# ScalarE's copy of the transposed maxima ahead of the fourth tile's square, in the steps of a gated cross-attention and ternary feed-forward kernel

### Which function is being tuned?

```python
def xattn(x, ctx):                      # x: (8, 1024, 512), ctx: (8, 64, 256)
    q, k, v = x @ Wq + bq, ctx @ Wk + bk, ctx @ Wv + bv      # split into 16 heads of 32
    p = softmax(einsum('bhqd,bhkd->bhqk', q, k) / sqrt(32), axis=-1)
    return einsum('bhqk,bhkd->bhqd', p, v) @ Wo + bo         # heads joined again
def ffn(x):
    scale = max(act_scale, 1e-5)
    x_dq = clip(round(x / scale), -127, 127) * scale
    return x_dq @ (ternary_weight - 1).T + bias
x = x + tanh(g_xattn[0]) * xattn(layernorm(x), ctx_512)
x = x + tanh(g_ffn[0]) * ffn(layernorm(x))
```

### What was edited?

In steps 1 to 14 ScalarE's fixed order becomes `scaled_norm2` of tile 0, copy of the maxima, square of tile 3, `scaled_norm2` of tile 1, where the square stood before the copy. Nothing else is moved; the loop's conditions are only rewritten to give that order. The prologue and the last group keep theirs.

```diff
                     if t < 2 and has(s + 2):
                         normalise(s + 2, slot, t + 2)
                         high_xn(s + 2, t + 2)
-                    if t != T - 2 and has(s - 1):
-                        deviation2(s - 1, 1 - slot, min(t + 1, T - 1))
-                    if t == T - 2:
-                        scaled_norm2(s - 1, 1 - slot, 0)
-                if has(s):
-                    max_rows(s)
+                    if t < T - 2:
+                        deviation2(s - 1, 1 - slot, t + 1)
+                scaled_norm2(s - 1, 1 - slot, 0)
+                max_rows(s)
+                deviation2(s - 1, 1 - slot, T - 1)
                 scaled_norm2(s - 1, 1 - slot, 1)
                 high_qT(s + 1, 0)
                 probabilities(s, 0)
```

### Where does the old version spend its time?

How to read it: one execution, slowest core, us unless ns; L and a number is a source line. 1 busy time by engine, 2 the same in 40 slices (tenths; PEclk the granted TensorE clock), 3 DMA queues, 4 the chain that set the end, 5 groups by cost and what they waited for, 6 DMA issues and landing times.

```text
span 616.3 us, 12086 instructions
## 1 busy us (share of the span) xinstructions
PE 560.8 (91%) x4547; PEld 275.2 (45%) x4576; DVE 485.6 (79%) x945; ACT 400.9 (65%) x618; POOL 423.1 (69%) x349
## 2 busy tenths in 40 slices
PE   2889799999989999999999999999989999996994
PEld 1334445454444545454454545444444545443541
DVE  5978668879687887879696887879796885848485
ACT  3767685775957485776848486776847577281751
POOL 4686559577594949678685949678684958465774
PEclk9899999999999999999999999999999999999997
DMA  8962772867669393876759392885749374634215
GB/s 309 271 176 74 120 206 52 248 103 194 152 127 225 63 269 63 258 108 178 163 105 248 60 274 61 256 112 162 181 65 278 62 211 65 171 59 120 71 34 170
DMA packets 176008, 94.37 MB, mean 153 GB/s; under 512 B 166608, under 2 KB 167120, under 8 KB 170064
## 3 DMA queue, kind: packets, MB, share of 16 engines
q1 hardware_dynamic: 175952, 93.61, 62.3%
HBM read 38.80 MB, written 16.78 MB: 90 GB/s over the span
## 4 chain that ended last, share of the span: by engine, by line
PE 58%; DVE 18%; ACT 8%; issue 6%; DMA 5%; POOL 3%; SPq 1%; DVEq 0%; ACTq 0%; POOLq 0%
PE ps_proj L366 38%; PE ps_score L427 9%; DVE res L898 4%; PE ps_proj L500 4%; DVE nmax L891 3%; DMA attT<-att_hilo 3%; DVE res L928 3%; PE ps_score L399 2%; DVE att_hilo L957 2%; POOL res L1208 2%; DVE a L914 2%; ACT y L696 2%; ACT attT L654 1%; ACT nmaxT L654 1%; PE ps_tr L366 1%
## 5 line engine op out<-in xcount | busy, mean ns | idle before, releaser
L366 PE MATMUL ps_proj<-wo_hi,attT 128*128 128x512 f16 x512 | 163.3, 380 | 7.0 <-DMA attT<-att_hilo 4.7
L366 PE MATMUL ps_proj<-xnT,wq_hi 128*128 128x512 f16 x512 | 153.9, 383 | 3.1 <-DMA xnT<-xn_hilo 3.1
L1197 POOL TENSOR_TENSOR pT_lo<-p,pT_hi 128x1024 f16<-128x1024 f32 x48 | 101.8, 2134 | 52.9 <-ACT pT_hi L691 52.9
L1186 POOL TENSOR_TENSOR xn_hilo<-xn,xn_hilo 128x512 f16<-128x512 f32 x64 | 76.4, 1204 | 38.5 <-ACT xn_hilo L654 38.5
L366 PE MATMUL ps_proj<-xnT,wq_lo 128*128 128x512 f16 x256 | 97.6, 381 | 0.0
L366 PE MATMUL ps_proj<-wo_lo,attT 128*128 128x512 f16 x256 | 97.0, 379 | 0.0
L1208 POOL TENSOR_TENSOR res<-res,bias_b 128x512 f32<-128x512 f32 x64 | 79.5, 1271 | 19.9 <-DVE pT_lo L875 19.5
L891 DVE TENSOR_REDUCE nmax<-ps_score 128x16 bf16<-128x1024 f32 x64 | 76.5, 1219 | 13.2 <-PE ps_score L399 13.1
L366 PEld LDWEIGHTS ps_proj<-wo_hi,attT 128*128 128x128 f16 x512 | 49.9, 98 | 72.7 <-issue 8.2
L1204 POOL TENSOR_TENSOR res<-res,bo_b 128x512 f32<-128x512 f32 x64 | 80.3, 1285 | 0.0
L366 PEld LDWEIGHTS ps_proj<-xnT,wq_hi 128*128 128x128 f16 x512 | 47.2, 98 | 66.4 <-issue 11.7
(11 more groups left out here) (120 smaller groups left out, 1112.4 us busy)
## 6 DMA issues: line engine op xcount, KB each, us to landing
res<-in_x SPq DMA_DIRECT2D x16, 1024.0 KB, 5.9
x_in<-in_x SPq DMA_DIRECT2D x15, 1024.0 KB, 7.2
out_x<-res SPq DMA_DIRECT2D x15, 1024.0 KB, 5.2
x_in<-in_x SPq DMA_DIRECT2D x2, 512.0 KB, 4.6
y<-in_L_xattn_Wq SPq DMA_DIRECT2D x1, 1024.0 KB, 8.0
pT_hi<-in_L_ffn_ternary_weight SPq DMA_DIRECT2D x1, 1024.0 KB, 5.7
att<-in_L_xattn_Wo SPq DMA_DIRECT2D x1, 1024.0 KB, 7.8
attT<-att_hilo SPq DMA_TRANSPOSE x45, 3.0
```

Of the source, the lines that this page charges most:

```text
L366: last = pe.matmul(dst, lhsT, rhs, start=k0 and n == 0, stop=k1 and n == len(pairs) - 1)
L1186: gp.tensor_tensor(xn_hilo[:, t, 1, :], xn[:, t % 2, :], xn_hilo[:, t, 0, :], ALU.subtract).then_inc(xn_split, 1)
L1197: gp.tensor_tensor(pT_lo[:, 2 * c:2 * c + 2, :].rearrange("p a n -> p (a n)"), p32[:, c % 2, :], pT_hi[:, 2 * c:2 * c + 2, :].rearrange("p ...
```

### How long did it take before?

| what | before |
|---|---|
| median of 3 runs | 618.19 us (617.78 to 619.02) |
| profiled execution, time and span | 618.23 us, 616.3 us |
| granted TensorE clock, mean | 0.991 |
| PE busy | 560.8 us, 91% |
| DVE busy | 485.6 us, 79% |
| ACT busy | 400.9 us, 65% |
| POOL busy | 423.1 us, 69% |
| the chain that ended last: PE, DVE, ACT | 58%, 18%, 8% of the span |
| PE idle before the second scoring (L427) until `nmaxT` was copied | 13.1 us in 15 waits |

### What was predicted before the run?

TensorE was taken to bound the steps, idling for ScalarE's copy of the maxima. Some 0.7 us saved per step over 14 steps, 9.8 us, from 618.2 us gave 608.4 us, between 605.0 and 612.5 us.

### Faster or slower?

The kernel now needs 1.6% less time.

The kernel takes 608.91 us, the median of 4 runs (608.29 to 611.56), against 618.22 us (617.78 to 619.02) in the runs of the kernel before that stood beside them. The ratio estimated from all these runs is 0.9842, with a 95% interval of 0.9802 to 0.9881 (the quotient of the two medians is 0.9849).

A forecast was written before the change was run, and what follows sets the result against it.

The forecast's parts named there:

- The main cause: ScalarE in each step: tile 3's square delays the copy of the maxima, for which TensorE waits 0.94 us.
- The first scoring 0.87 us sooner: Second scoring's start: copy ahead of the square lets copy and first scoring start some 0.87 us earlier.
- The exponentials move up by less, and take back 0.17 us at the fourth scoring: Fourth scoring: exponentials come only about 0.33 us sooner, releasing it at about 336.2 where TensorE could reach it at 336.05.
- Nothing behind it in the step takes more, so 0.7 us are left: Rest of the step after the fourth scoring: no further loss, some 0.7 us of the 0.87 us left.
- 14 steps of 0.7 us, 9.8 us: Whole run: the step's gain of some 0.7 us repeats over 14 steps, 9.8 us in total.
- the low end of the range: Whole run: 605.0 us, if the whole wait for the copy of the maxima is gained 14 times.
- The other side, a later square that reaches TensorE: VectorE's variance, rounding and low query parts: 0.35 us later reaching TensorE in 14 steps, about 623 us; chance of slower 0.03.

### Why was the prediction right?

It gave 608.4 us, within 605.0 to 612.5 us, and the kernel took 608.91 us: faster by 1.6%, clear of the noise, since the interval of the ratio ends at 0.9881.

**The main cause** is the one it named: ScalarE, in its fixed order, spent 0.72 us on the square of tile 3 (which VectorE can take later without harm) while the transposed maxima already lay ready, and TensorE stood idle for the copy. With the copy ahead of the square, TensorE's idle time before the second scoring fell from 13.1 to 1.0 us, what is left being the prologue's, and a regular step from 34.62 to 33.96 us. With plain copies in place of all DMA transposes the two orders gave 34.61 and 33.97 us, so it isn't the landing of a transfer. With the copy first but made to wait for the mean that the square waits for, a step took 34.13 us: 0.16 us of the step was the wait ahead of the square, and the other 0.48 us, by difference, the square's own time.

**The first scoring 0.87 us sooner**: measured 0.86 us.

**The exponentials move up by less, and take back 0.17 us at the fourth scoring**: right in kind; measured 0.14 us. That it was this wait was shown by a kernel with the exponentials ahead of the first query part and VectorE's variance moved out of GpSimd's way: the wait went and a step fell from 33.97 to 33.77 us. With the exponentials sooner alone, a step rose to 35.13 us, for another reason, told below.

**Nothing behind it in the step takes more, so 0.7 us are left**: slightly off; 0.66 us were left. The missing 0.06 us lie in VectorE's low part of the last exponentials, which now begins while GpSimd still clips the quantised activations, and takes 1.30 us in place of 1.23 us. The forecast saw nothing there: it did not count what runs on GpSimd beside VectorE.

**14 steps of 0.7 us, 9.8 us**: this is the term that was mis-sized, because it took the one step that was read for all 14. From the copy of the maxima of group 0 to that of group 15 only 8.0 us were won: 0.86 us, then 7.84 us in 13 steps, 0.60 us on average, less 0.66 us on the way to the copy of group 15. TensorE's wait for the copy had been 0.94 us in only 11 of the 14 steps, and 0.77, 0.72 and 0.27 us in the others: 12.1 us in all, not the 13.2 us that the low end of the range took. In step 14, with the 0.27 us, the copy came 0.81 us sooner and the first scoring 0.33 us, so that 0.48 of the 0.66 us only say that the copy moved further than TensorE's work. Three of the other steps are long in both kernels and won 0.32, 0.89 and 0.33 us; two of them are of regular length with plain copies in place of the DMA transposes, the third is told below.

The span still fell by 9.5 us, because the prologue was 0.81 us and the tail 0.65 us shorter, in code that the change left alone. In the tail the granted clock was 0.83 in the last 23.3 us before, and 0.93 in the last 22.8 us after; in turn it was 0.94 after and 1.00 before in the 29 us ahead of the copy of group 15. These are means between the two levels of 1.2 and 2.4 GHz: in that stretch after, matmuls of 0.38 us took 0.63 us for a while, behind idle times of TensorE of 0.96 and 1.92 us; before, idle times of 0.95 and 1.92 us in the same place had no such consequence. By the copy of group 15 this had cost 0.18 us. The tail's 0.65 us lie at the last 16 matmuls, behind a wait of 4.9 us for a DMA transpose in both kernels: they took 6.2 us before, at a granted clock of 0.58 between 606 and 613 us, and 5.3 us after, at 0.76 between 597 and 604 us. So the close agreement of the whole time is in part luck; that of the step is not.

**The other side, a later square that reaches TensorE**: did not happen. VectorE reads the square's sum about 0.3 us later than before (it waits 1.20 us for it, in place of 0.88 us), but has time to spare behind it: later in the step it waits 1.95 us for the second query part, before and after. With the square put back by 0.91 us more a step rose by 0.19 us, and that came from ScalarE: a gap between the copy and the normed tile that waits for it, which the square fills in the changed order.

### What carries over to other kernels?

On an engine with a fixed order, look at what stands ahead of the operation that releases the bottleneck: if it is needed later and the release is already possible, putting the release first is worth at most the lesser of what stood ahead of it (here the square's 0.72 us and 0.14 us of waiting for its mean, together the 0.86 us that were won) and the bottleneck's wait (0.94 us). Then follow the two engines to their next meeting, because the second release (here the exponentials) moves up by less, and what is lost there is subtracted. Measure the distance between two marks in the repeated part, which showed 0.06 us here, rather than whole runs, whose prologue varied by several us.

### What did the runs show of the hardware?

An operation of VectorE on 128x4 elements took 2.14 us when it began at the same moment as a GpSimd subtraction of 2.13 us (236.82 and 236.81), 0.52 us when 0.49 us of one were left, and 0.17 us at the least. The records show no wait, only a long operation. The subtraction with two inputs in SBUF behaves alike: it took 1.73, 1.41 and 1.30 us when 0.65, 0.33 and 0.22 us of GpSimd's clip were left, and 1.23 us with 0.15 us or less left. In the first three cases it ended 1.07 to 1.08 us behind the clip, so about 0.15 us of its 1.23 us pass while it is held up. The Trainium skill, "SBUF — State Buffer", section "Who interferes with whom", says that VectorE and GpSimd share a pair of SBUF ports, that a VectorE instruction contends for it in a two-port mode, or with two SBUF inputs beside a GpSimd instruction that reads SBUF, and that whoever issues first gets the pair for the whole instruction while the other is blocked. The trace agrees, with these durations; that the operation on 128x4 elements runs in a two-port mode is not shown.

This costs the kernel time before and after the change as well. In one of the long steps of either kernel the same operation took 2.14 us; in the kernel before:

```profile
443.41 0.38 DVE L864 BATCH_NORM_AGGREGATE mv<-st 128x2 f32<-128x6 f32 x4 [0.50 <-DVE st L871]
443.82 2.14 DVE L866 TENSOR_SCALAR ve<-mv 128x4 f32<-128x4 f32 x1
```

It came some 0.35 us later than in a regular step, missed the end of GpSimd's operation and waited for the next one. That step took 36.64 us, 2.0 us more than a regular one, of which 1.16 us are there by the time of the first tile's product with V; with plain copies in place of the DMA transposes, in the old order, the same step took 35.77 us, 1.16 us more than the others. In the kernel with plain copies, the exponentials sooner and the variance moved, no step is longer than the others. Why the operation came late there is not shown.
